# Three units of a sorted mixture of experts go through all eight experts instead, with a new order of the pieces

## The diff under test

The first unit of layer one and the last two units of layer two become "dense" jobs of one unit each: after the router, the unit's transposed rows go through all eight experts (a group of four blocks per expert, so 32 blocks), VectorE adds the second bias, and a blend adds the expert's rows to X times that expert's gate, which is 0 for those not chosen. They have no ranks, scatter, gather or combine. The second layer's windows become 2, 4, 4, 4, 1, 1. The first unit's expert weights come straight from the inputs. The beginning is rearranged: X is loaded in parts of 1, 1, 2, 4, 4, 4 units, and the weight loads, the copy of the experts' rows and the zeroing of the sorted buffers become pieces in the scheduled order. All durations of the scheduler are changed, it does three rounds forward and backward and keeps the shortest plan, and `URGE` is replaced.

```diff
-WINDOWS = ((1, 3, 4, 4, 4), (2, 4, 4, 4, 2))
+WINDOWS = ((1, 3, 4, 4, 4), (2, 4, 4, 4, 1, 1))
+DENSE = ((0, 0), (1, 4), (1, 5))
+X_PARTS = ((0, 1), (1, 1), (2, 2), (4, 4), (8, 4), (12, 4))
+ROUNDS = 3
 URGE = {
...
+            if job.dense:
+                piece("SP", 0.5 * g.rows, ("load_w", n), unit_name("load_w", n - 1), old_rows, ("rows", 0) if job.kin else None, lag=3.4)
...
+    for _ in range(ROUNDS):
+        plans.append(plan(urgent, before, behind, delay, lent))
+        ends = plans[-1][1]
+        _, urgent, *_ = plan(ends, behind, before, lambda a, b: delay(b, a), {})
+    span, done, order, bank_of, lent_before = min(plans, key=lambda p: p[0])
...
             def load_w(g):
...
+                if g.dense and g.job.kin == 0:
+                    sp.dma_start(row[:, 0, 0:FF], w1[g.expert]).then_inc(w1_loaded[g.slot], 16)
+                    sp.dma_start(row[:, 0, FF + 2:], b2[g.expert].partition_broadcast(P)).then_inc(w1_loaded[g.slot], 16)
+                    return
...
             def up(g, q, a, m):
...
+                if g.dense:
+                    for f in range(2):
+                        mm = pe.matmul(h[:, 2 * P * f:2 * P * f + 2 * P], w1b[:, g.slot, 0, P * f:P * f + P],
+                                       denseT(g.job)[:, P * a:P * a + 2 * P], start=True, stop=True)
+                    mm.then_inc(e_H, 1)
+                    return
...
+            def blend(g):
+                job, unit = g.job, g.job.unit(0)
+                dve.wait_ge(e_y, g.number + 1)
+                dve.wait_ge(d_gate, job.number + 1)
+                if g is not job.groups[0]:
+                    blended_in(GROUPS[g.number - 1])
+                done = c_x[job.f] if g is job.groups[-1] else blended
+                for i in range(UNIT):
+                    x = x_tile(UNIT * unit + i)
+                    dve.scalar_tensor_tensor(x, yb[:, g.slot, i, :], every_gate[:, job.kin % DENSE_RING, 0, i, g.expert:g.expert + 1],
+                                             x, ALU.mult, ALU.add).then_inc(done, 1)
```

More of the change, by code:

```diff
@@ L42 @@
 OSB = 4
+DENSE_RING = 2
+X_PARTS = ((0, 1), (1, 1), (2, 2), (4, 4), (8, 4), (12, 4))
+PART_OF = [c for c, (_, n) in enumerate(X_PARTS) for _ in range(n)]
 ZCOL, XCOL, DTCOL = 0, D_INNER, 2 * D_INNER + 2 * NSTATE
@@ L61, in __init__ @@
         self.first = sum(WINDOWS[f][:w])
[L62 removed]
         self.halves = halves_of(self.nu)
[L64 removed]
+        self.unit_base = sum(job.nu for job in past)
+        self.half_base = sum(len(job.halves) for job in past)
+        self.kin = sum(job.dense == self.dense for job in past)
+        self.gathers = sum(job.nu for job in past if not job.dense)
+        group = sum(len(job.groups) for job in past)
+        pair = sum(len(g.pairs) for job in past for g in job.groups)
+        sort = sum(len(job.groups) for job in past if not job.dense)
+        assert not self.dense or self.nu == 1
+        self.nb = 0 if self.dense else blocks_for(self.nt)
+        firsts = range(0, NEXP * GROUP if self.dense else self.nb, GROUP)
         self.groups = []
[L66 to L68 removed]
+        for i, first in enumerate(firsts):
+            n = GROUP if self.dense else min(GROUP, self.nb - first)
             pairs = [(pair + k, 2 * k, min(2, n - 2 * k)) for k in range(-(-n // 2))]
             pair += len(pairs)
[L71 to L72 removed]
+            self.groups.append(Group(group + i, sort + i, self, first, n, pairs))
+        self.group_end = group + len(self.groups)
+        self.sort_end = sort + (0 if self.dense else len(self.groups))
         self.pair_end = pair
+        self.turned, self.dense_before = 0, None
+        if self.dense:
+            self.turned = 0 if number == len(JOBS) - 1 else 2
+            self.dense_before = next((job for job in past[::-1] if job.dense and job.turned == self.turned), None)
     def unit(self, u):
@@ L79, with __init__ @@
 class Group:
-    def __init__(self, number, job, first, n, pairs):
+    def __init__(self, number, sort, job, first, n, pairs):
         self.number, self.job, self.first, self.n, self.pairs = number, job, first, n, pairs
-        self.slot, self.turn = number % RING, number // RING
+        self.dense, self.expert = job.dense, first // GROUP
+        self.slot, self.sort = number % RING, sort
+        self.rows = n if not self.dense else 2 if self.job.kin == 0 else 1
 class Window:
@@ L96, in halves_of, with rows_loaded, stores_until @@
     return [list(range(u, min(u + 2, nu))) for u in range(0, nu, 2)]
-def loaded_blocks(slot, upto):
-    return sum(g.n for g in GROUPS[:upto + 1] if g.slot == slot)
+def rows_loaded(slot, upto):
+    return sum(g.rows for g in GROUPS[:upto + 1] if g.slot == slot)
+def stores_until(slot, upto):
+    return sum(1 for g in GROUPS[:upto + 1] if g.slot == slot and not g.dense)
 def make_jobs():
-    jobs, unit, half, group, pair = [], 0, 0, 0, 0
+    jobs = []
     for number, (f, w) in enumerate(JOBS):
-        job = Job(number, f, w, unit, half, group, pair)
-        jobs.append(job)
-        unit, half, group, pair = unit + job.nu, half + len(job.halves), job.group_end, job.pair_end
+        jobs.append(Job(number, f, w, jobs))
     return jobs
 ALL = make_jobs()
+SORTS = [job for job in ALL if not job.dense]
 GROUPS = [g for job in ALL for g in job.groups]
+SORT_GROUPS = [g for g in GROUPS if not g.dense]
 PAIRS = [(g, q, a, m) for g in GROUPS for q, a, m in g.pairs]
 MOST_BLOCKS = max(job.nb for job in ALL)
+SLOT_BLOCKS = [max(job.nb for job in SORTS[s::SORTED]) for s in range(SORTED)]
 MOST = max(UNIT * n for n in (*WINDOWS[0], *WINDOWS[1], *PREPARED))
@@ L121, with summed @@
 PREP_OF = [p for p in PREP for _ in range(p.nu)]
-GATHERED = [(job.number, u) for job in ALL for u in range(job.nu)]
+GATHERED = [(job.number, u) for job in SORTS for u in range(job.nu)]
+UNIT_OWNER = [(job, u) for job in ALL for u in range(job.nu)]
+ZERO_WIDTH = YG_RING * 2 * UNIT
+def summed(f, unit):
+    job, u = next((job, unit - job.first) for job in ALL if job.f == f and job.first <= unit < job.first + job.nu)
+    return ("blend", job.groups[-1].number) if job.dense else ("combine", job.number, u)
 assert sum(WINDOWS[0]) == sum(WINDOWS[1]) == sum(PREPARED) == UNITS
@@ L177, in unit_name, with slot_free @@
         return (kind, n) if n >= 0 else None
-    for c in range(NT // 8):
-        piece("SP", 1.8, ("x", c), if_ge(c - 1, "x", c - 1), lag=3.0)
+    def slot_free(ru):
+        if ru < XN_RING:
+            return None
+        owner, u = UNIT_OWNER[ru - XN_RING]
+        return ("turn", owner.number, u) if owner.dense else ("landed", ru - XN_RING)
+    for c, (_, n) in enumerate(X_PARTS):
+        piece("SP", 0.7 * n, ("x", c), if_ge(c - 1, "x", c - 1), lag=3.5)
+    piece("SP", 1.0, ("router", 0), ("x", 0), lag=3.5)
@@ L181, in turns @@
+    piece("SP", 0.5, ("b1", 0), ("router", 0), lag=3.0)
+    piece("SP", 4.0, ("w2", 0), ("router", 0), lag=4.0)
+    piece("SP", 5.0, ("weights", 0), ("router", 0), lag=3.0)
+    piece("SP", 5.0, ("rows", 0), ("router", 0), lag=9.0)
+    last_zero = None
     for s in range(SORTED):
-        piece("SP", 4.0, ("zero", s), if_ge(s - 1, "zero", s - 1), lag=4.0)
+        for k in range(0, SLOT_BLOCKS[s], ZERO_WIDTH):
+            piece("SP", 0.165 * min(ZERO_WIDTH, SLOT_BLOCKS[s] - k), ("zero", s, k // ZERO_WIDTH), last_zero, ("router", 0), lag=5.0)
+            last_zero = ("zero", s, k // ZERO_WIDTH)
@@ L206, in turns @@
[L206 to L210, removed]
+            piece("ACT", 1.53, ("xn", j, u), ("moments", j), slot_free(ru + u), ("xn", j, u - 1) if u else None)
@@ new lines, in turns @@
+        for h, units in enumerate(job.halves):
+            piece("PE", 0.9 * len(units), ("logits", j, h), ("xnT", j, units[-1]), until=("lg", j, h))
+            piece("DVE", 0.22, ("lg", j, h), ("logits", j, h), ("lg", j, h - 1) if h else None)
+        piece("DVE", 1.1 + 0.053 * job.nt, ("top0", j), ("lg", j, len(job.halves) - 1))
+        piece("DVE", 1.2 + 0.053 * job.nt, ("top1", j), ("top0", j))
+        piece("ACT", 0.12, ("ex", j), ("top1", j), table="exp")
+        if not job.dense:
+            piece("PE", 0.35, ("rank", j), ("top1", j), until=("place0", j))
+            piece("DVE", 0.6 + 0.025 * job.nt, ("place0", j), ("rank", j))
+            piece("DVE", 1.0 + 0.018 * job.nt, ("place1", j), ("place0", j))
+            piece("DVE", 1.55 + 0.067 * job.nt, ("place2", j), ("place1", j))
@@ new lines, in turns @@
+        old = [d for d in ALL[:j] if d.dense][-DENSE_RING] if job.dense and job.kin >= DENSE_RING else None
+        piece("DVE", 0.9 if job.dense else 0.52, ("gate", j), ("ex", j), None if job.dense else ("place2", j),
+              None if old is None else ("blend", old.groups[-1].number))
+        if not job.dense:
+            for u in range(job.nu):
+                before = sorted_before[-SORTED] if len(sorted_before) >= SORTED else None
+                piece("POOL", 10.1, ("scatter", j, u), ("place2", j), if_ge(u - 1, "scatter", j, u - 1),
```

(181 more changed lines are left out.)

396 lines of the change are left out of this document (216 added, 180 removed), and 23 rows, old and new, of the table URGE.

## The program it belongs to

```python
def ffn(x):                       # xf: 8192 tokens x 128
    logits = xf @ Wr + br         # 8 experts
    topk_w, topk_idx = jax.lax.top_k(logits, 2)
    topk_w = jax.nn.softmax(topk_w, axis=-1)
    gate = jnp.sum(jax.nn.one_hot(topk_idx, 8) * topk_w[..., None], axis=1)
    h = jax.nn.relu(jnp.einsum('th,ehf->etf', xf, W1) + b1[:, None, :])
    y = jnp.einsum('etf,efh->eth', h, W2) + b2[:, None, :]
    return jnp.einsum('te,eth->th', gate, y)
...
x = x + 0.5 * ffn(layernorm(x))
x = x + mixer(layernorm(x))   # in_proj, conv + silu, chunked scan, gate, norm, out_proj
x = x + 0.5 * ffn(layernorm(x))
```

## The kernel as it stood

| | before |
|---|---|
| time, median of 3 | 966.8 us (962.59 to 967.26) |
| profiled execution, its own time | 966.81 us |
| span of that execution | 965.1 us |
| TensorE busy | 748.0 us (78%) |
| ScalarE busy | 642.4 us (67%) |
| VectorE busy | 611.9 us (63%) |
| GpSimd busy | 509.7 us (53%), nearly all scatters and gathers |
| chain that ended last | GpSimd 26%, issue 21%, VectorE 15%, TensorE 14% |

### Profiler output for the unedited kernel

The page is one execution under the profiler, slowest core; times in us unless marked ns, Lnnn a source line. Parts: engine busy times, 40 slices in busy tenths (PEclk is TensorE's granted clock), DMA queues, the critical chain, the costliest instruction groups (busy, mean ns, idle before and its releaser), DMA issues.

```text
span 965.1 us, 18626 instructions
## 1 busy us (share of the span) xinstructions
PE 748.0 (78%) x5155; PEld 622.1 (64%) x5155; DVE 611.9 (63%) x1972; ACT 642.4 (67%) x1602; POOL 509.7 (53%) x541
## 2 busy tenths in 40 slices
PE   1266789797988699997699889799998886785820
PEld 1265677786766487786586667577777765775820
DVE  4242846646875759899588699979566873361131
ACT  1225478756877899899788779988988764633410
POOL 2317773777677275004167773005705677764674
PEclk9997789999899899999889999999999999898875
DMA  8987398696488556542745554536658764689752
GB/s 168 387 233 215 107 273 263 190 267 188 144 254 242 178 142 191 145 130 68 231 131 157 170 137 126 165 91 173 183 129 251 200 197 132 183 264 267 207 137 64
DMA packets 182195, 178.12 MB, mean 185 GB/s; under 512 B 19792, under 2 KB 163920, under 8 KB 181328
## 3 DMA queue, kind: packets, MB, share of 16 engines
q1 hardware_dynamic: 165712, 143.34, 52.2%
q0 software_dynamic: 16384, 33.59, 11.8%
HBM read 126.72 MB, written 51.72 MB: 185 GB/s over the span
## 4 chain that ended last, share of the span: by engine, by line
POOL 26%; issue 21%; DVE 15%; PE 14%; SPq 10%; DMA 10%; ACT 2%; POOLq 0%; DVEq 0%; ACTq 0%
POOL yg L798 16%; POOL sorted_in L781 10%; PE bank L1074 3%; DMA sorted_out<-yb 3%; DVE acc L1446 3%; SPq L679 3%; SPq L613 3%; DMA yg<-sorted_out,idx 2%; DMA xb<-sorted_in 2%; DVE X L1355 2%; SPq L656 2%; DMA sorted_in<-xn,idx 2%; SPq L666 1%; PE bank L1091 1%; PE bank L1048 1%
## 5 line engine op out<-in xcount | busy, mean ns | idle before, releaser
L781 POOL DMA_INDIRECT sorted_in<-xn,idx x256 | 253.4, 990 | 273.2 <-DVE idx L1331 172.8
L798 POOL DMA_INDIRECT yg<-sorted_out,idx x256 | 250.5, 979 | 171.5 <-DMA sorted_out<-yb 96.1
L855 ACT ACTIVATE hb<-bank,w1b 128x128 f32<-128x128 f32 x652 | 185.5, 374 | 100.1 <-PE bank L1074 74.5
L1074 PE MATMUL bank<-xbT,w1b 128*128 128x128 f32 x1304 | 190.9, 296 | 32.8 <-DMA w1b<-w_dram 26.8
L1074 PEld LDWEIGHTS bank<-xbT,w1b 128*128 128x128 f32 x1304 | 175.0, 209 | 54.5 <-DMA w1b<-w_dram 33.3
L1091 PE MATMUL bank<-w_sb,hb 128*128 x1304 | 180.1, 285 | 14.0 <-ACT hb L855 10.4
L1091 PEld LDWEIGHTS bank<-w_sb,hb 128*128 128x128 f32 x1304 | 166.0, 199 | 33.6 <-issue 32.8
L1446 DVE SCALAR_TENSOR_TENSOR acc<-bank,conv_w_sb,acc 128x510 f32<-128x510 f32 (+2 forms) x192 | 142.6, 744 | 14.0 <-ACT acc L909 9.2
L1355 DVE SCALAR_TENSOR_TENSOR X<-yg,gate,X 128x128 f32<-128x128 f32 x256 | 73.1, 347 | 63.5 <-DMA yg<-sorted_out,idx 62.3
L1345 DVE TENSOR_TENSOR yb<-bank,w1b 128x512 f32<-128x512 f32 x84 | 56.2, 669 | 89.3 <-PE bank L1091 89.1
L847 ACT ACTIVATE xbT<-bank 128x512 f32<-128x512 f32 x84 | 49.5, 589 | 60.5 <-PE bank L1063 59.6
(11 more groups left out here) (154 smaller groups left out, 1149.0 us busy)
## 6 DMA issues: line engine op xcount, KB each, us to landing
w1b<-w_dram SPq DMA_DIRECT2D x326, 193.0 KB
xb<-sorted_in SPq DMA_DIRECT2D x74, 256.0 KB
sorted_out<-yb SPq DMA_DIRECT2D x74, 256.0 KB, 4.5
csb<-cs_rows SPq DMA_DIRECT2D x32, 512.0 KB
sorted_in<-yg SPq DMA_DIRECT2D x6, 1024.0 KB, 10.0
X<-in_x SPq DMA_DIRECT2D x8, 512.0 KB, 6.3
sorted_in<-xn,idx POOLq DMA_INDIRECT x256
yg<-sorted_out,idx POOLq DMA_INDIRECT x256
```

The source lines that it names most:

```text
L781: pool.indirect_dma_start(out=sorted_in[j % SORTED], out_offset=bass.IndirectOffsetOnAxis(ap=idx[:, j, k, t:t + 1], axis=0), in_=xn[:, ru ...
L798: pool.indirect_dma_start(out=yg[:, gu % YG_RING, k, i, :], out_offset=None, in_=sorted_out[j], in_offset=bass.IndirectOffsetOnAxis(ap=idx ...
L855: ins = act.activation(hb[:, q % 2, k, f, :], bank[H_BANKS[q % 2]][:, P * (2 * k + f):P * (2 * k + f) + P], ACT.Relu, bias=w1b[:, g.slot, ...
L1074: mm = pe.matmul(bank[H_BANKS[q % 2]][:, P * (2 * k + f):P * (2 * k + f) + P], w1b[:, g.slot, a + k, P * f:P * f + P], xbT[:, g.number % 2 ...
```

## Expected

The prediction saw two thin ends, with idle TensorE and serial GpSimd scatters and gathers, around a full middle. Gains of 20 us at the start, 17 at the end and 7 from the order gave 966.8 - 44, about 922 us, range 895 to 950.

## Measured

Run time went down by 7.8%.

The changed kernel takes 887.2 us (median of 10 runs) against 963.5 us of the kernel before beside it: a ratio of 0.922, 95% interval 0.918 to 0.925.

The account below looks back on a forecast made before the run.

Parts of the forecast that it names:

- the dense units at the two ends: First unit of layer one and last two of layer two, made dense: 37 of the 44 us forecast as gain.
- 7 us for the order: Middle of the program: new order and refitted durations may close some of the idle 10 to 15%, estimated at 7 us.
- the middle full: From 240 to 380 us TensorE is busy for 122.6 of 140 us, ScalarE and VectorE for 117 and 100 us.
- The price on TensorE: Expert matmuls: 96 dense blocks at 102 us replace 38 sorted ones at 40 us and 6 us of transposes, 56 us more.
- The end: Last two units: 40 us tail shrinks to 8, 40 us more dense work, 25 us of it in gaps: 17 us gained.
- The start: First unit and smaller first loads: about 15 us more dense work against some 37 us of idle time filled, about 20 us gained.
- routing of the next window: At the start, unsorted unit 0 and smaller first loads let routing of the next three units start perhaps 30 us sooner.
- The slower side: Dense blocks push the last mixing work back, 56 us paid in full, only 32 us of tail returned: about 990 us; slower, 0.10.

## Looking back

### Why the prediction was wrong

**The main cause of the gain is the new order of the pieces, not the dense units.** With every unit sorted as before, but with the new beginning, the new durations, three rounds of the scheduler and a table of urgencies fitted to those pieces, the kernel took 917.5 us, 0.951 of the kernel before: 47 of the 76 us. With the three dense units, the new beginning and the new durations, but the table of the kernel before (the old table) and one round, it took 968.9 us, 1.007 of it. The forecast let the dense units at the two ends carry 37 of its 44 us. It counted 7 us for the order, an estimate for which it named no row. This is the term that failed: it was too small by some 40 us, which is more than the 35 us by which 922 us missed 887.

**How the order gains.** In the kernel before, TensorE had no work for 217 us of 965: 62 us in the first 120 us, 91 us from there to the last sum of the mixer and 64 us behind it. The all-sorted kernel with the fitted order has 180 us: 55, 70 and 56. More than half of the difference lies in the middle. The forecast called the middle full and yet put its idle time at 10 to 15%, which is right (91 of 700 us are 13%); it mis-sized what an order can take from it, which is 21 us in the middle alone. The orders that gain also start the mixer sooner, beside the experts of layer one: its first sum comes at 338.1 us in the all-sorted kernel and at 257.1 us in the kernel after, against 376.8 before and 372.4 us with the old table. The Trainium skill, in "Perfetto Trace Analysis", § Optimization Strategy, says that a kernel whose most-contended engine changes over time may be improved by interleaving its regimes. The all-sorted run is in line with that, with its 0.951 and the earlier mixer; that the interleaving brought all of the gain is not shown.

**The price on TensorE: right in kind, 28 to 43 us instead of 56.** The forecast priced 96 dense blocks at 102 us against 46 us saved on 38 sorted ones. The dense blocks cost 99 us (49.3 up, 49.9 down, the latter the 384 dense of the 1,536 downward matmuls). A sorted block, transpose included, had cost 1.31 us (425.8 us for 326), so 38 of them are 50 us, and that leaves 49 us more. But the 288 sorted blocks that stayed cost 1.24 us each instead of 1.31, 19 us less, which makes 31 us, close to the 28 measured. Part of that came with the order and not with the dense units: between the all-sorted kernel and the one with three dense units, their tables fitted by the same search for the same length of time, TensorE's busy time rose from 739.9 to 783.2 us, by 43 us. The mean granted clock rose from 0.921 before to 0.955 after, and in the tail from 0.78, where TensorE was busy for 80 of 145 us, to 0.97, where it was busy for 79 of 90 us (means over stretches at 1.2 and at 2.4 GHz, 1.0 being the upper level); the sorted upward matmul's mean fell from 296 to 285 ns. The Trainium skill, in "TensorE: Matmul & The Clock Gate", Part 1, says that the clock follows how busy the engine has been; these two tails agree with that.

**The end: right in what it gains, by terms that were both too large.** The forecast counted 17 us for the last two units: 40 us more of TensorE work against 25 us of gaps filled and 32 us of tail saved. With them alone dense the kernel took 898.8 us (0.936), and all sorted 0.951 of the kernel before: 1.5% or 15 us; added to a dense start they give 2.1%, about 20 us (0.952 to 0.931). In the profiled executions TensorE's work grew by 27 us (739.9 to 766.5) and its idle time fell by 48 us (180.3 to 132.1), where 40 and 57 were counted, so that the two errors nearly cancelled. The tail behind the last sum of the mixer is then 108.5 us instead of 133.7. In the kernel after, 4.7 us are left behind the last matmul, instead of 39.5 before.

**The start: wrong.** 20 us were counted for the first unit together with the smaller first loads. With that unit alone dense the kernel took 912.4 us, 0.952 of the kernel before against 0.951 with all sorted; on top of a dense end it gives 0.5% at most, within the intervals. It was reasoned that routing of the next window could begin 30 us sooner. In the kernel after, the second window's scatters begin at 48.5 us instead of 69.0, but the third window's at 100.9 instead of 109.4: GpSimd waits 22 us for those indices, and the lead shrinks to 8.5 us. Much of that lead needs no dense unit: all sorted, with the new beginning and order, the two windows' scatters begin at 57.4 and 100.2 us. With the first unit alone dense they begin at 48.9 and 95.2 us. And what filled the idle start was mainly the dense unit's own price: in the first 120 us TensorE had 17 us more work than all sorted (82.3 against 65.3), while the unit's 32 dense blocks instead of 15 sorted ones cost some 14 us (an estimate from 1.03 us for a dense and 1.24 us for a sorted block in the kernel after).

**The slower side had its place, but another mechanism.** The forecast's slower case was that dense work would push the last mixing work back, for some 990 us. With the old table the mixer did end 72 us later (892.3 instead of 820.5 us), which ate the 71 us by which the tail shrank. But not one dense upward matmul ran between 120 and 892.3 us. Of the 72 us, 48 are more TensorE work in that stretch and 24 are more idle time. Sorted expert work moved into it: behind the mixer's end one sorted upward matmul was left, where before there were 248. And the middle was poorly filled: 240 matmuls from 440 to 520 us, where the all-sorted kernel with a fitted order ran 454.

**The sum.** In shares of the time before: the new order with the new beginning and durations 4.9% (47 us), the three dense units on top of it 2.1% (20 us), and 0.9% (9 us) by which the change's own table is better than the fitted one of these runs. That makes the 76 us. Of the dense units' share the end gives 1.5 to 2.1% and the start 0 to 0.5%.

**What stays open.** The new beginning and the new durations were not run alone, so what they add to the 47 us isn't separated; in the first 120 us, where the beginning acts most directly, the all-sorted kernel has 7 us less of idle TensorE. Each set of pieces was fitted once, and the intervals hold the spread of executions, not that of fits. Two tables for the same pieces, the change's own and the fitted one, differ by 0.9%, so the 4.9% stands clear of that, while the end's 1.5 to 2.1% and the start's 0 to 0.5% may hold some luck of the fit. Three rounds with the old table gave 1.4% (1.007 to 0.993), the fitted table 6.2% more (0.993 to 0.931), both with the dense units in. The old table had been fitted to other pieces and durations, so these two figures say what an unfitted order costs this kernel, not what dense units would do in the order of the kernel before.

### What to carry to other kernels

When a change brings both a new algorithm for some pieces and a refitted order of all pieces, price the order from the idle time of the busiest engine over the whole span, stretch by stretch: here the middle looked 88% full, and a new order of the same sorted work still took 37 us of TensorE's idle time, 21 of them from the 91 us in the middle. With 47 us in all it was worth more than the dense units at both ends (20 us). A shorter tail is a gain only if the work ahead of it does not end later: here an unfitted order gave a tail 71 us shorter and no gain at all. To tell the two apart, fit the order anew, by the same method and effort, with and without the new algorithm.

### What was not expected

- A dense block is cheaper than a sorted one, mostly because it needs no transpose. In the kernel after, 96 dense blocks cost 1.03 us each on TensorE (99.2 us) and 288 sorted ones 1.24 us (357.4 us), of which 0.15 us is the transpose. So going through all eight experts, 32 blocks, costs some 33 us of TensorE where the 15 sorted blocks of one unit would cost some 19 us: 1.8 times the time for 2.1 times the blocks.
- With the same 5,385 matmuls, TensorE was busy for 807.6 us in the kernel with the dense units, the old kernel's table and one round, and for 776.3 us in the kernel after, 150 against 144 ns each. The experts' matmuls cost the same in both (454 and 457 us); the difference lies in the others, most of them the mixer's. From 440 to 480 us, where the former ran only 94 matmuls, its mean granted clock was 0.64. A poor order is seen twice: in idle time, and in slower matmuls beside it.
